# A prologue remade: maxima over partitions by TensorE and VectorE, row 0's keys, values and attention output kept on chip, weight loads issued earlier

## The chip, the cores and the metric

The kernel runs on one core of a Trainium2 chip. The core has five engines with queues of their own: TensorE (PE in the profile, its weight loads PEld), VectorE (DVE), ScalarE (ACT), GpSimd (POOL) and SyncE (SP), which here issues every DMA. An engine takes the instructions of its queue in order and waits on semaphores. The metric is the device time of one execution in microseconds; less is better.

## What is computed

A gated cross-attention block and a gated feed-forward block over x of 8 rows (the batch), 512 tokens each, 512 wide:

```
x = x + tanh(g_x) * xattn(layernorm(x), ctx, mask)       # 16 heads of 32
x = x + tanh(g_f) * ffn(layernorm(x))
xattn: q = h Wq' + bq;  k, v = ctx Wk' + bk, ctx Wv' + bv   (ctx: 8 x 64 x 512)
       p = softmax(clip(q k' / sqrt(32), +-50), masked)     # over 64 context tokens
       layernorm(clip(rs, 0, 0.3) * ((p v) Wo' + bo)) * gamma + beta
ffn:   gate = silu(bit(x, gate_w) + gate_b);  val = bit(x, val_w) + val_b   # 512 -> 2048
       bit(gate * val, out_w) + out_b                                       # 2048 -> 512
bit(x, w): x rounded to 8 bits per token (scale 127 / max|x|),
           w rounded to -1, 0, 1 times mean|w|
```

## The kernel before, in words

**Rows and the body.** The kernel works row by row, each row in NT = 4 tiles of 128 tokens. The function `body(b, prev, ffn, att, pre)` exists once for each engine and is run in lockstep for b = -1 (called FIRST), 0, a hardware loop over 1 to 5, 6 and 7. In one body an engine does the FFN of row b, the attention of row b + 1 (called a) and the first layernorm of row b + 2 (called c), interleaved over t = 0 to 3 and, inside, over n (or i) = 0 to 3, the four 512-wide columns of the FFN. The order of the instructions is written out by hand in these bodies; nothing is planned by a program. For b = -1 there is no FFN: t = 0 makes the queries of row 0, t = 1 the scores and exponentials, t = 2 the products of probabilities and values (`weighted`, PV) and the attention output, t = 3 the output projection (`project`) and the update of x of the first tile. The FFN of row 0 begins with `gate_val(0, 0)` in body 0, right after `project` of the second tile.

**The prologue** is what runs ahead of these bodies. Five matrices are loaded (context, Wk, Wv, Wq, Wo), transposed on PE through four PSUM banks used in turn (`product`, bank n % 4; n counts 12 copied by ACT, 8 of Wq and Wo split into a float16 high and low part by `highs` on ACT and `lows` on DVE, and 8 for keys and values), and the keys and values of all eight rows are made by 8 products (L1727) of float32. The number of the product in turn decides which copy has to free its bank. DVE adds the biases (L1414, L1416), cleans the results of NaN and too large values by five operations (`clean`, L1343 to L1347), and takes their maxima. The first layernorm of row 0's four tiles is in `xa` (two places), and its output is transposed on PE (`first_h_transpose`, L1520) and split in `first_h_high` and `first_h_low`.

**Scales.** Queries, keys, values, Wq and Wo are scaled to float16 by five numbers, each the largest of all 128 partitions. DVE makes the maximum within a partition (`amax1`), GpSimd takes it over the partitions (`largest_of_all`, `partition_all_reduce`, L696), and DVE makes the scale (`scale_up`, L1356 and L1357), to which `highs`, the key parts and `values_up` are bound.

**DRAM.** The scaled keys (high and low) are stored in `k_dram`, the values in `v_dram`; SP waits for both stores and then loads the keys (8 DMAs) and the values (2 DMAs) of a row into `kcur` and `vcur`, row 0 included. The attention output of a tile is written to `c_tok`, split by `c_high` on ACT (L863) and `c_low` on GpSimd (L656), and transposed by a DMA (`c_T`, L464) in order to be the weights of `project` (L1576). In the same way the layernorm output of rows 1 to 7 is split by `h_high` (L780) and `h_low` (L651) and transposed by a DMA (`h_T`, L457), always through `both16[0]`, so that each tile waits for the DMA of the one before.

**Weights.** gate_w (weight 0), val_w (1) and out_w (2) are loaded in four chunks of 1 MB. ACT sums their absolute values (`sum_abs`, L744), DVE adds up (`weight_sum`, L1020), PE sums over the partitions (`weight_total`, L1490), DVE makes the scale (`weight_scale`), ACT or DVE rounds (`round_w` L750, `weight_round` L1035), DVE clips (`weight_clip` L1044, or L1036), PE transposes eight groups (`weight_transpose`, L1512), ACT and DVE copy four each or ACT all eight (`weight_copy`, L756 and L1056). Gate is clipped in the prologue and transposed in body -1 at t = 0; val is summed at t = 0 and 1, rounded and clipped around t = 2 and transposed at t = 3; out is done at t = 2 and in body 0. `projection_scales` (L1325 to L1339, DVE) is at the start of t = 3, ahead of the statistics (L1145) of the projected tile. The bias `bo`, which it makes, is the last product of `project`.

**Queue order around the change.** PE in body -1: `query` 0 to 3 with the gate transposes between, the eight scores, PV 0 and 1, `weight_total(1)`, PV 2 and 3, `project(0, 0)`, then all eight val transposes. GpSimd in the prologue: two roots of the layernorm, maxima 0 and 1, two roots, maximum 2, the three bias parts, maximum 3, a root, maximum 4. SP: Wq and Wo, 11 tables, the biases, tiles 2 and 3 of row 0 when the tile before them is transposed (L540), gate chunks, val chunk 0, val 1 and 2 when the 12 products are made, biases in DRAM, keys of row 0, val chunk 3, values.

## Time and profile before

| | |
|---|---|
| median of 3 runs | 789.41 us (789.35 to 790.25) |
| the profiled execution | 790.48 us, its span 788.6 us |
| PE busy | 706.3 us (90%), 4214 matmuls |
| DVE busy | 627.2 us (80%) |
| ACT busy | 531.9 us (67%) |
| GpSimd busy | 315.9 us (40%) |
| mean granted TensorE clock | 0.965 |

Times in the trace are counted from the first instruction. A busy share is an average over the whole: the first 160 us and the rest are very different kernels. The granted clock is a share of 2.4 GHz; 0.5 is the level of 1.2 GHz, and a value between is a stretch with both. In a timeline line the bracket gives how long the engine had been idle before, and the instruction whose end let it go on; "issue" is idle time with no releaser in the profile.

### The profile page before, as it was taken

How to read it: one execution, taken by the hardware profiler on the slowest of the kernel's cores; microseconds unless marked ns; L12 is line 12 of the kernel's file. 1: busy time of each engine (PE TensorE's matmuls, PEld its weight loads, DVE VectorE, ACT ScalarE, POOL GpSimd, SP SyncE). 2: the span in 40 equal slices, each digit the busy share in tenths (PEclk: the TensorE clock that was granted, in tenths of full speed). 3: DMA queues.
4: the chain of work that ended last, by engine and by line, in shares of the span. 5: the costliest groups of instructions: out<-in, count | busy, mean ns of one | idle time of the engine just before them, and what ended most of it. 6: DMA issues, size and time to landing. Idle time of an engine off the chain costs nothing.

```text
span 788.6 us, 13489 instructions
## 1 busy us (share of the span) xinstructions
PE 706.3 (90%) x4214; PEld 337.3 (43%) x4214; DVE 627.2 (80%) x1297; ACT 531.9 (67%) x691; POOL 315.9 (40%) x485
## 2 busy tenths in 40 slices
PE   4586755778999999999999999999999999999997
PEld 4342332333444444444444444444444544454443
DVE  6787959389777987798779877987788787778885
ACT  3356866676856885679567865796579657856554
POOL 5100133332455345444454445444634552354340
PEclk9798786799999999999999999999999999999999
DMA  8482276511354426432643354335433543243412
GB/s 293 136 319 84 87 225 138 138 29 41 82 118 96 100 57 133 96 81 69 126 103 80 83 119 105 76 80 120 112 73 80 112 103 67 55 81 81 95 41 67
DMA packets 181182, 82.36 MB, mean 104 GB/s; under 512 B 160262, under 2 KB 160518, under 8 KB 180507
## 3 DMA queue, kind: packets, MB, share of 16 engines
q1 hardware_dynamic: 181146, 81.93, 42.5%
q8 instruction: 18, 0.29, 0.2%
q14 instruction: 18, 0.14, 0.1%
HBM read 39.41 MB, written 10.51 MB: 63 GB/s over the span
## 4 chain that ended last, share of the span: by engine, by line
PE 44%; DVE 29%; issue 10%; ACT 7%; DMA 6%; POOL 3%; SPq 0%; DVEq 0%; POOLq 0%; ACTq 0%
PE psum L1576 17%; PE psum L1542 12%; PE psum L1567 7%; DMA arena<-arena 4%; DVE psum L1106 2%; PE psum L1546 2%; ACT arena L853 2%; DVE delta L1164 1%; DVE stats L1145 1%; DVE arena L1111 1%; DVE stats L1061 1%; DVE xmax L1191 1%; DVE delta L1173 1%; DVE stats L1179 1%; PE psum L1603 1%
## 5 line engine op out<-in xcount | busy, mean ns | idle before, releaser
L1542 PE MATMUL psum<-ternary,xqT 128*128 128x512 f16 x1024 | 260.3, 381 | 3.6 <-DVE xqT L1136 2.5
L1542 PEld LDWEIGHTS psum<-ternary,xqT 128*128 128x128 f16 x1024 | 98.0, 98 | 122.9 <-issue 5.7
L1567 PE MATMUL psum<-ternary,arena 128*128 128x512 f16 x496 | 121.6, 379 | 1.7 <-DMA arena<-arena 1.7
L612 POOL TENSOR_TENSOR rstd<-var_e,minus_half 128x1 f32<-128x1 f32 x64 | 39.8, 623 | 200.3 <-DVE var_e L1157 109.9
L790 ACT ACTIVATE arena<-psum,dequant 128x512 f32<-128x512 f32 x128 | 86.5, 680 | 47.2 <-PE psum L1546 47.1
L1576 PE MATMUL psum<-wo_hi,arena 128*128 128x512 f16 x256 | 84.8, 394 | 9.2 <-DMA arena<-arena 8.2
L1576 PE MATMUL psum<-arena,wq_hi 128*128 128x512 f16 x256 | 77.9, 386 | 7.7 <-ACT arena L844 6.8
L1119 DVE TENSOR_REDUCE hmax<-arena 128x1 f32<-128x1024 f32 x64 | 77.6, 1213 | 0.8
L798 ACT ACTIVATE arena<-arena,round_c,hscale 128x1024 f32<-128x1024 f32 x62 | 73.6, 1237 | 2.1 <-DVE hscale L1131 2.0
L1546 PE MATMUL psum<-bias_parts,inv_rows 128*128 128x512 bf16 x192 | 73.0, 380 | 0.0
L830 ACT ACTIVATE arena<-arena,round_c 128x1024 f16<-128x1024 f32 x62 | 70.9, 1144 | 0.3
L651 POOL TENSOR_TENSOR arena<-arena 128x512 f16<-128x512 f32 x28 | 39.1, 1398 | 76.7 <-ACT arena L780 70.0
L1567 PEld LDWEIGHTS psum<-ternary,arena 128*128 128x128 f16 x496 | 46.5, 98 | 54.5 <-issue 3.8
L1106 DVE SCALAR_TENSOR_TENSOR psum<-psum,dequant,valb_b 128x512 f32<-128x512 f32 x64 | 48.2, 753 | 18.8 <-PE psum L1542 18.8
L1111 DVE TENSOR_TENSOR arena<-psum,arena 128x512 f32<-128x512 f32 x64 | 44.3, 692 | 13.3 <-ACT arena L790 11.7
L1114 DVE SCALAR_TENSOR_TENSOR arena<-psum,dequant,arena 128x512 f32<-128x512 f32 x64 | 46.3, 745 | 9.5 <-ACT arena L790 9.0
L1576 PE MATMUL psum<-wo_lo,arena 128*128 128x512 f16 x128 | 50.4, 393 | 0.0
L1576 PE MATMUL psum<-arena,wq_lo 128*128 128x512 f16 x128 | 49.3, 385 | 0.0
L1623 PE MATMUL psum<-vcur,arena 128*64 128x66 f32 x1024 | 39.5, 235 | 10.1 <-DVE arena L1219 4.1
L1145 DVE BATCH_NORM_STATS2 stats<-psum 128x6 f32<-128x512 f32 x32 | 22.3, 696 | 31.6 <-PE psum L1576 31.6
L853 ACT ACTIVATE arena<-psum,scur 128x512 f32<-128x512 f32 x64 | 46.5, 774 | 1.3 <-PE psum L1604 0.8
L806 ACT ACTIVATE arena<-x_both,round_c,xscale 128x512 f32<-128x512 f32 x32 | 26.1, 815 | 29.4 <-DVE xscale L1201 29.2
(192 smaller groups left out, 1286.1 us busy)
## 6 DMA issues: line engine op xcount, KB each, us to landing
arena<-in_x SPq DMA_DIRECT2D x64, 256.0 KB, 2.8
out<-arena SPq DMA_DIRECT2D x31, 256.0 KB, 2.3
arena<-in_L_ffn_gate_w SPq DMA_DIRECT2D x4, 1024.0 KB, 10.3
arena<-in_L_ffn_out_w SPq DMA_DIRECT2D x3, 1024.0 KB, 7.9
ternary<-in_L_ffn_val_w SPq DMA_DIRECT2D x2, 1024.0 KB, 10.7
kcur<-k_scratch SPq DMA_DIRECT2D x64, 32.0 KB, 2.2
arena<-arena SPq DMA_TRANSPOSE x106, 3.0
ternary<-in_ctx SPq DMA_DIRECT2D x1, 1024.0 KB, 5.5
```

What stands on the lines that cost most here:

```text
L790: A.activation(gs[:, t % 2, n * CW:(n + 1) * CW], psG[n % 2], ACT.Silu, scale=dequant[:, t, 0:1]).then_inc(silu_done.sem, 1)
L798: A.activation(gs[:, t % 2, cols], gs[:, t % 2, cols], ACT.Identity, scale=hscale[:, t:t + 1], bias=round_c[:, 0:1]).then_inc(hq_ready.sem, 1)
L830: A.activation(hid16[:, cols], gs[:, t % 2, cols], ACT.Identity, bias=round_c[:, 2:3]).then_inc(h16_ready.sem, 1)
L853: A.activation(probs[:, j, :], psA[(j + 1) % 2][:], ACT.Exp, scale=scur[:, 0:1], bias=scur[:, 1:2]).then_inc(p_ready.sem, 1)
L1106: V.scalar_tensor_tensor(out=psV[n % 2], in0=psV[n % 2], scalar=dequant[:, t, 1:2], in1=valb_b[:, n * CW:(n + 1) * CW], op0=ALU.mult, op1= ...
L1111: V.tensor_tensor(part, psV[n % 2], part, ALU.mult).then_inc(hid_ready.sem, 1)
L1114: V.scalar_tensor_tensor(out=part, in0=psV[n % 2], scalar=dequant[:, t, 1:2], in1=part, op0=ALU.mult, op1=ALU.mult).then_inc(hid_ready.sem, 1)
L1119: V.tensor_reduce(hmax[:, t, h:h + 1], gs[:, t % 2, h * F // 2:(h + 1) * F // 2], AX, ALU.max, apply_absolute_value=True).then_inc(hm_read ...
L1542: ins = M.matmul(ps[:], xqT[:, t % 2, k, :], w[:, k, cols], start=(k == 0), stop=(k == KC - 1 and not biased))
L1546: ins = M.matmul(ps[:], inv_rows[:, t % 2, :], bias_parts[:, at:at + CW], start=False, stop=True)
L1567: ins = M.matmul(psO[:], hidT[t % 2][:, k, :], wo2[:, k, :], start=(k == 0), stop=(k == FC - 1))
L1576: ins = M.matmul(ps[:], lhsT, rhs, start=(n == 0), stop=(n == len(pairs) - 1))
```

## The change

Maxima over partitions: `largest_of_all` goes from GpSimd's queue. For each of the five numbers PE transposes the column `amax1[:, n]` into a row of a PSUM bank (`largest_in_a_row`), DVE takes the maximum of that row (`row_max`), and PE spreads it over the partitions by a product with ones (`largest_to_all`). The places of these in the queues are in the diff. Row 0: its four x tiles have four places of their own (`x0`), its keys and values are copied to `kcur` and `vcur` from SBUF, and its attention output is transposed on PE (`first_c_transpose`), split by ACT and DVE (`c_high`, `first_c_low`) without `c_tok` in float16 or a DMA. Key biases go from DVE to ACT. Gate loads and val chunks 0 and 1 are issued without waits. Gate's clips go from the prologue to the end of t = 0, its rounding to ACT's t = 0, its transposes to the end of t = 1; `weight_sum(1)` and `weight_total(1)` go to the end of the prologue and t = 0; val's rounding and clips and `projection_scales` go from t = 2 and 3 to the end of t = 1, before the PV products; the first four groups of val transposes go ahead of `project(0, 0)`. In all rows `h_high`, `h_low` and `h_T` take turns between the two places of `both16`.

```diff
+        x0 = [xa[:, 0, :], xa[:, 1, :], room(4)[:, 0:D], room(4)[:, D:2 * D]]
...
+        row_bank, all_max = psT[0:1, P:2 * P], psT[:, 0:5]
...
             def load_keys(row):
-                wait_alone(sp, s_met_sp, sc_done, row - 1, NPAIR)
+                if row is not FIRST + 1:
+                    wait_alone(sp, s_met_sp, sc_done, row - 1, NPAIR)
+                keys = k_cut.rearrange("p two (m b t) -> p (two m) b t", m=KC, b=B) if row is FIRST + 1 else k_dram
                 for i in range(HPC):
                     for q in range(2):
                         e = i % 2
                         head = HD * (2 * q + e)
                         sp.dma_start(kcur[HD * i:HD * (i + 1), q::2, e * T:(e + 1) * T],
-                                     k_dram[head:head + HD, :, row, :]).then_inc(k_loaded.sem, 16)
...
+                    if b is FIRST and t == 1:
+                        normed_x(c, 2)
                         sp.wait_ge(s_wtr, W_GROUPS)
                         for i in range(W_CHUNKS - 1):
                             load_w(2, i)
...
-                    if pre and t in (1, 2):
+                    if pre and t in (1, 2) and not (b is FIRST and t == 1):
...
-            sp.wait_ge(s_kv, 1)
-            sp.dma_start(k_dram.rearrange("p n b t -> p (n b t)"),
-                         k_cut.rearrange("p two n -> p (two n)")).then_inc(s_kvd, 16)
-            sp.wait_ge(s_kvd, K_STORED)
-            sp.wait_ge(s_zero, 3)
-            load_keys(0)
             sp.wait_ge(s_pe, N_ACT + N_QO + N_KV)
             load_w(1, 3)
+            sp.wait_ge(s_zero, 3)
+            sp.wait_ge(s_kv, 1)
+            load_keys(0)
+            sp.dma_start(k_dram.rearrange("p n b t -> p (n b t)"),
+                         k_cut.rearrange("p two n -> p (two n)")).then_inc(s_kd, 16)
             sp.wait_ge(s_kv, 2)
-            sp.dma_start(v_dram.rearrange("(r p) n -> p r n", p=P), blocks(v_all)).then_inc(s_kvd, 16)
-            sp.wait_ge(s_kvd, K_STORED + 16)
+            for e in range(2):
+                sp.dma_start(vcur[e * T:(e + 1) * T, :, e * HD:(e + 1) * HD],
+                             v_all[0:T, 0:D].rearrange("p (j e d) -> p j e d", e=2, d=HD)[:, :, e, :]
+                             ).then_inc(v_loaded.sem, 16)
+            sp.dma_start(v_dram.rearrange("(r p) n -> p r n", p=P), blocks(v_all)).then_inc(s_vd, 16)
...
-            ln1_root(0, 1)
-            wait(pool, rs1, 0, 2)
-            largest_of_all(0)
-            largest_of_all(1)
-            pool.wait_ge(s_amax, 2)
-            ln1_root(0, 2)
-            ln1_root(0, 3)
-            wait(pool, rs1, 0, NT)
-            largest_of_all(2)
-            pool.wait_ge(s_amax, 3)
+            for t in range(NT):
+                ln1_root(0, t)
             bias_to_parts()
-            pool.wait_ge(s_bpart, PARTS)
-            largest_of_all(3)
-            pool.wait_ge(s_amax, 4)
             ln1_root(1, 0)
-            wait(pool, rs1, 1, 1)
-            largest_of_all(4)
-            pool.wait_ge(s_amax, 5)
...
+                        if b is FIRST and t == 0:
+                            round_w(0, n)
...
+                        if b is FIRST:
+                            for i in range(W_CHUNKS // 2):
+                                round_w(1, i)
+                            for g in range(W_GROUPS // 2):
+                                weight_copy(0, g)
...
-            sum_abs(0, 0)
...
+            for m in range(KC):
+                i = N_ACT + N_QO + m
+                act.wait_ge(s_pe, i + 1)
+                A.activation(kv_raw[:, (m // 2 + 1) % 2, m % 2 * D:(m % 2 + 1) * D], bank[i % SETUP_BANKS],
+                             ACT.Identity, bias=bk_c[:, m:m + 1]).then_inc(s_kraw, 1)
+                if m % 2:
+                    first_h_high(2 + m // 2)
+            for c in range(W_CHUNKS):
+                sum_abs(0, c)
+            for c in range(W_CHUNKS - 1):
+                sum_abs(1, c)
...
-                    if b is FIRST and t == 3:
-                        projection_scales()
-                        weight_clip(1, 1)
...
-                        for i in range(NPAIR // 2):
+                        for i in range(NPAIR // 4):
                             bound(i)
+                        projection_scales()
+                        for i in range(NPAIR // 4, NPAIR // 2):
+                            bound(i)
+                        for i in range(W_CHUNKS // 2, W_CHUNKS):
+                            weight_round(1, i)
+                        for i in range(W_CHUNKS // 2):
+                            weight_clip(1, i)
                     if b is FIRST and t == 0:
                         q_low(a, KC - 1)
...
                     if b is FIRST and t == 0:
                         values_up()
+                        for i in range(W_CHUNKS):
+                            weight_clip(0, i)
+                        weight_scale(1)
+                    if b is FIRST and t == 1:
                         dve.wait_ge(s_wcopy, W_GROUPS // 2)
-                        dve.wait_ge(s_kvd, K_STORED)
+                        dve.wait_ge(s_kd, 16)
+                        wait(dve, k_loaded, 0, 16 * 2 * HPC)
                         for g in range(W_GROUPS // 2, W_GROUPS):
...
+            x_stats(0, 2)
+            row_max(1)
+            x_stats(0, 3)
             scale_up(1)
             lows(0, wq_hi, wq_lo)
             first_h_low(0)
+            for t in range(2, NT):
+                x_shift(0, t)
             lows(1, wo_hi, wo_lo)
             first_h_low(1)
...
+                    row_max(2)
                 if i == KC - 2:
                     first_h_low(3)
-                    weight_sum(0)
                 if i == KC:
+                    row_max(3)
+                if i == KC + 2:
+                    weight_scale(0)
                     scale_up(3)
                     then(V.tensor_scalar(down_s[:], amax[:, 2:3], amax[:, 3:4], 2.0 * D, ALU.mult, ALU.mult))
                     V.tensor_scalar(att_scale[:], att_scale[:], down_s[:, 0:1], None, ALU.mult).then_inc(s_const, 1)
...
-                    weight_scale(0)
+                if i == KC:
+                    weight_sum(0)
             dve.wait_ge(s_vmax, KC // 2)
             V.tensor_reduce(amax1[:, 4:5], vmax[:, 0:KC // 2], AX, ALU.max).then_inc(s_amax1, 1)
+            dve.wait_ge(s_khi, 1)
+            V.scalar_tensor_tensor(out=k_cut[:, 1, :], in0=kT_all, scalar=up[:, 3:4], in1=k_cut[:, 0, :],
+                                   op0=ALU.mult, op1=ALU.subtract).then_inc(s_kv, 1)
+            x_stats(1, 0)
+            row_max(4)
+            q_low(0, 0)
+            q_low(0, 1)
+            x_shift(1, 0)
+            weight_sum(1)
...
+            def largest_in_a_row(n):
+
+                if n:
+                    pe.wait_ge(s_up, n)
+                pe.wait_ge(s_amax1, n + 1)
+                M.transpose(row_bank, amax1[:, n:n + 1], eye[:]).then_inc(s_amaxT, 1)
+
+            def largest_to_all(n):
+
+                pe.wait_ge(s_rmax, n + 1)
+                M.matmul(all_max[:, n:n + 1], ones[0:1, :], row_max_at[:, n:n + 1], start=True,
+                         stop=True).then_inc(s_amax, 1)
...
                             wait(pe, c_ready, a, NT)
+                        if b is FIRST and t == 3:
+                            pe.wait_ge(s_c0_lo, NT)
+                            for g in range(SETUP_BANKS):
+                                weight_transpose(1, g)
...
                     if b is FIRST and t == 3:
-                        for g in range(W_GROUPS):
+                        for g in range(SETUP_BANKS, W_GROUPS):
                             weight_transpose(1, g)
...
-                            if b is FIRST and i == 1:
-                                weight_total(1)
+                            if b is FIRST and i:
+                                first_c_transpose(i - 1)
...
-                        if b is FIRST and t == 0:
-                            if i == 2:
-                                pe.wait_ge(s_free_dve, N_QO + N_KV)
-                            for g in ((), (), (0, 1), range(2, W_GROUPS))[i]:
-                                weight_transpose(0, g)
+                        if b is FIRST and (t, i) == (0, 1):
+                            largest_in_a_row(4)
+                            largest_to_all(4)
+                            weight_total(1)
...
+                    if b is FIRST and t == 1:
+                        pe.wait_ge(s_free_dve, N_QO + N_KV - KC)
+                        for g in range(W_GROUPS):
+                            weight_transpose(0, g)
+                    if b is FIRST and t == 2:
+                        first_c_transpose(NT - 1)
...
+            largest_in_a_row(0)
+            largest_to_all(0)
+            largest_in_a_row(1)
+            largest_to_all(1)
...
                 product(projected(lambda k: wkT[:, k, m * P:(m + 1) * P], lambda k: ctxT_all[:, k, :]))
                 if m % 2:
                     first_h_transpose(2 + m // 2)
+                if m == 1:
+                    largest_in_a_row(2)
+            largest_to_all(2)
...
                 product(projected(lambda k: ctxT_all[:, k, r * P:(r + 1) * P], lambda k: wvT[:, k, :]))
-                if r == 0:
-                    weight_total(0)
+            largest_in_a_row(3)
+            largest_to_all(3)
+            weight_total(0)
```

## Rows read from the trace of the kernel before

**Rows 1.** windows: stretch, length, busy us of PE, PEld, DVE, ACT, POOL; PEclk, DMA share, GB/s.

```profile
65.20:95.00 29.80, 17.87 (x112) 9.22 (x111) 26.77 (x37) 24.68 (x25) 3.85 (x5) 0.83 0.24 80
...
95.00:131.40 36.40, 19.01 (x159) 10.10 (x159) 27.62 (x50) 22.85 (x27) 10.85 (x9) 0.72 0.69 184
...
300.00:380.80 80.80, 79.02 (x482) 36.62 (x481) 66.73 (x146) 58.09 (x78) 38.59 (x58) 1.00 0.44 97
...
77.00:82.00 5.00, 4.86 (x12) 1.64 (x12) 4.83 (x8) 4.86 (x7) 2.15 (x1) 0.55 0.37 126
...
142.00:147.00 5.00, 5.00 (x15) 1.66 (x12) 0.42 (x1) 1.77 (x3) 1.07 (x1) 0.56 0.54 169
```

**Rows 2.** waits of DVE, first 131.4 us: total, times, longest.

```profile
DVE amax L1356 <- POOL amax L696: 9.8, 2, 5.3
...
DVE wsum L1020 <- ACT valb_b L744: 7.4, 2, 5.1
```

**Rows 3.** timeline 28 to 65 us: start, length; maxima on GpSimd and the products.

```profile
33.99 7.03 PE L1727 MATMUL psum<-ternary 128*128 128x512 f32 x16
...
40.25 0.21 DVE L1401 TENSOR_SCALAR amax<-bq_max,amax 128x1 f32<-128x1 f32 x1
...
48.64 0.38 POOL L696 PARTITION_ALL_REDUCE amax<-amax  x1 [9.55 <-issue]
...
54.62 10.55 PE L1727 MATMUL psum<-ternary 128*128 128x512 f32 x24
```

**Rows 4.** timeline 60 to 92 us: DVE's work on keys and values.

```profile
60.84 1.29 DVE L1416 TENSOR_TENSOR arena<-psum,delta 128x512 f32<-128x512 f32 x2
...
72.73 2.35 DVE L1453 SCALAR_TENSOR_TENSOR ternary<-ternary,up 128x2048 f16<-128x2048 f32 x1
...
86.04 0.69 DVE L1343 TENSOR_SCALAR ternary<-arena 128x1024 f32<-128x1024 f32 x1
...
90.70 1.22 DVE L1457 TENSOR_REDUCE vmax<-ternary 128x1 f32<-128x1024 f32 x1
```

**Rows 5.** timeline 69 to 87 us: ACT's rounding and one query.

```profile
69.73 6.05 ACT L750 ACTIVATE arena<-arena,round_c,wrec 128x2048 f32<-128x2048 f32 x3
...
85.00 0.78 ACT L844 ACTIVATE arena<-psum,bq_c,down_q 128x512 f32<-128x512 f32 x1 [0.97 <-DVE arena L1087]
...
86.44 0.62 ACT L848 CAST arena<-arena 64x512 f16<-64x512 f32 x1
```

**Rows 6.** timeline 78 to 130 us: DVE's work on the weights and scales.

```profile
78.43 4.62 DVE L1044 TENSOR_SCALAR arena<-arena 128x2048 f32<-128x2048 f32 x4
...
96.56 2.48 DVE L1056 TENSOR_SCALAR ternary<-psum 128x1024 f16<-128x1024 f16 x4
...
115.69 2.07 DVE L1036 TENSOR_SCALAR ternary<-ternary 128x2048 f32<-128x2048 f32 x1
...
119.95 1.23 DVE L1036 TENSOR_SCALAR ternary<-ternary 128x2048 f32<-128x2048 f32 x1
...
123.19 0.15 DVE L1325 TENSOR_TENSOR rs_down<-amax 128x1 f32<-128x1 f32 x1
...
129.25 2.18 DVE L1044 TENSOR_SCALAR arena<-arena 128x2048 f32<-128x2048 f32 x1
```

**Rows 7.** timeline: the first two products of probabilities and values.

```profile
105.48 3.63 PE L1623 MATMUL psum<-vcur,arena 128*64 128x66 f32 x64 [3.75 <-DVE arena L1208]
```

**Rows 8.** timeline 126 to 159 us: the way into the FFN of row 0.

```profile
126.73 0.60 ACT L863 CAST x_both<-arena 128x512 f16<-128x512 f32 x1
...
140.55 0.83 ACT L806 ACTIVATE arena<-x_both,round_c,xscale 128x512 f32<-128x512 f32 x1
...
147.13 0.70 DVE L1145 BATCH_NORM_STATS2 stats<-psum 128x6 f32<-128x512 f32 x1 [4.53 <-PE psum L1576]
...
151.37 0.69 DVE L1061 BATCH_NORM_STATS2 stats<-arena 128x6 f32<-128x512 f32 x1 [3.54 <-DMA arena<-in_x]
...
158.58 0.78 ACT L844 ACTIVATE arena<-psum,bq_c,down_q 128x512 f32<-128x512 f32 x1 [2.73 <-PE psum L1576]
```

216 lines of the change are left out of this document (111 added, 105 removed).

## The prediction, made before the changed kernel was run

> **What bounds the kernel now.** I read the windows view first. A row in the middle of the loop takes 80.8 us, of which TensorE (PE) is busy 79.0 [rows 1]; the change can win or lose only in the prologue, up to the first gate product of row 0. There PE is far from full: between 65.2 and 131.4 us VectorE (DVE) is busy 54.4 of 66.2 us, PE 36.9 [rows 1], so DVE's queue sets the pace. DVE's waits come next: 9.8 us in two waits for GpSimd's maximum over partitions, 7.4 us for ScalarE's (ACT) sums of the weights [rows 2]. The timeline gives the rest. The eight key and value products run from 34.0 to 65.2 us; three take 10.55 us [rows 3], 3.5 each, so 28 of these 31 us are PE's own work.
>
> The profiled execution took 790.48 us (span 788.6 and 1.9 around it), 1.07 above the median of 789.41. I sum against 790.48 and take 1.1 off.
>
> **Stage 1, to the first product.** The all-reduce on GpSimd lasts 0.38 us but follows the input written at 40.5 us only at 48.6 [rows 3]. In its place stand a transpose, a DVE maximum of one row and a product, nowhere shown; bounds 0.3 us (two 0.15 us steps) and 2 us (one 128x1024 maximum, 1.22 [rows 4], and waits); I take 0.9, nearest to the small steps. The first scale is there some 4 us sooner, at 24.3, and `highs(0)` starts. But `lows(0)` now stands behind two tiles' statistics, `row_max(1)` and `scale_up(1)`, at 27.2, and takes 2.7; then a low part (0.7) and the shifts of tiles 2 and 3 (0.3), whose two norms on ACT (0.8 each) stand before `highs(1)`. ACT starts that at 32.3, gives the first of four parts at 33.0, DVE frees its bank at 33.8, and the first product starts at 33.8 against 34.0 [rows 3]. Gain: none, since what was sooner is spent on work put in front.
> The Trainium skill (VectorE: DVE Perf Modes, "Why `tensor_reduce` can't reduce along partition axis") says to use GpSimd for reductions over partitions. By that and the 0.38 us, the five exchanged reductions would cost 5 x 0.5 = 2.6 us more on the path than the old ones. The row shows 8 us from input to result, so the trace doesn't agree, and the sum needs neither.
>
> **Stage 2, products.** 33.8 + 28 + 1.7 for two tile transposes and two small steps = 63.5. The key biases move from DVE to ACT (2.8 us less on DVE). DVE gets the first two keys' tiles at 41.5, does a low part and a row (0.9) and the clean with its maximum (4.66 + 1.22 [rows 4]): 48.9; a wait of 0.6 for PE's second tile, a scale 0.7 and a low part 0.7: 50.9; the second clean and maximum and a small reduction: 57.0; the value biases 1.3 [rows 4]: 58.3. There `row_max(3)` waits for a transpose queued on PE behind all four value products: 63.7. So 5.4 us of DVE idle take the place of the longer of the two old waits on GpSimd [rows 2]; what is late next is the values' chain, and it waits for PE's 28 us, which nothing here shortens.
>
> **Stage 3, values, DVE alone.** Two cleans of 4.66 each, two maxima of 1.22, the second pair of bias adds 1.29, the low part of the keys 2.35 [rows 4], then 1.2 for statistics, 2.8 for two `q_low`, and 3.0 of small steps: 21.9. `weight_sum(1)` is at 85.6. The four clips (4.62 [rows 6]) have moved behind.
>
> **Stage 4, queries 2 and 3.** PE's queue has `largest_in_a_row(4)`, `largest_to_all(4)` and `weight_total(1)` between query 1 and query 2. The last waits for DVE's 85.6, so query 2 starts at 85.7; before it ran from 77 to 82 [rows 1]. PE has then done almost nothing for 7 us, as before, when the query ran at a granted clock of 0.55, the level of 1.2 GHz, in 4.9 us [rows 1]: done 90.6. ACT: query 2 (0.78 + 2 x 0.62), one `round_w` (6.05/3), query 3 [rows 5] = 6.1, so 96.7, and `q_low(3)` 1.4: scores at 98.1. DVE is idle about 9.8 us here. What is late next is all of its work behind.
>
> **Stage 5, DVE before the attention products.** `values_up` 1.7, four clips 4.6, scale 0.6, statistics, root on GpSimd and shift 2.0, four bounds 2.5, two roundings with their clips 2 x 2.5 (1.23 the clip [rows 6]), two clips 2.4, four copies 2.5 [rows 6], and `projection_scales`. That took 6.06 from 123.19 to 129.25, with GpSimd subtracting beside it. While GpSimd subtracted, the clip of 1.23 took 2.07 [rows 6]. Now GpSimd has no `c_low`; I take 4.4 (bounds 4.0 and 6.1), nearest to its steps added up. Sum 25.7: 123.8. The four PV products waited only for the bounds, 105.5 [rows 7]; the second now waits for the last copy, 123.8. This is the price of putting the val weights and the projection scales before the attention.
> The Trainium skill (GPSIMD Engine Reference, "Key points") says GpSimd shares its SBUF interfaces with VectorE. By that the 4.4 holds only while GpSimd rests. By the bare row the sum would be 1.6 us longer.
>
> **Stage 6, attention.** Two PV products take 3.63 [rows 7]. Behind the last weight copy stand one PV (1.8), the statistics and first output (2.1, one of them beside it), then for each of four tiles a PV or an output, transposes, a copy of 0.60 [rows 8] and a low part. Transposes and low part are not in the trace in this place; bounds 0.4 and 1.0 each, and I take 0.65 and 0.7, nearest to the copy. As three engines take turns, a tile comes every 1.8 to 2.1 us: the last high copy is done 8.6 us after the last weight copy, 132.4, its low part 133.1. Before, the last high copy ended at 127.3 [rows 8]. The DMA transposes that it removes held ACT and PE, while DVE worked behind them on what is now done earlier; so their going gives only what stage 5 has already taken. GpSimd's four `c_low` become DVE's four low parts, 2.8 us, of which only the last lies on the path, counted.
>
> **Stage 7, to the FFN of row 0.** ACT has the same list behind the last high copy: three sums, a copy, four weight copies, a norm, two weight copies, rounding. That took from 127.33 to 141.38 [rows 8]: 14.05. Now 132.4 + 14.05 = 146.5. The other branch, four weight transposes 2.0, the projection 3.0 at 2.4 GHz and DVE's 7.3 of statistics, gives 133.1 + 12.3 = 145.4, which ACT's list covers with 0.3 us (rounding starts at 145.7). Then transposes 0.7 and the second projection: its 13 products ran at a granted clock of 0.56 [rows 1], done at 147.1 [rows 8], 5.0 us behind the xq transposes. PE had waited over 2 us for the rounding, and does so again: done at 152.4, 5.3 late.
> Part of it is given back. PE then has two gate/val chunks and two queries, 42 products at half the slow ones' 0.43 us and small steps, 9.6; it took 11.4, until ACT read query 1 at 158.6 [rows 8]. DVE had stood 3.5 us for the x tile of row 2 [rows 8]; its load now comes about 2 us later, behind `h_low` on GpSimd and the DMA transpose in SP's queue, and DVE finds it ready. So query 1 is read at 152.4 + 9.6 = 162.1: **3.5 us late**.
>
> **Edits with one answer.** In the loop `h_high(3)` no longer waits for a DMA transpose, but `h_low(3)` stands behind `update_resid` on GpSimd and the wait was 0.2 us: 0, bounds -0.2 and 0.1 x 6 rows. The gate and val loads start about 9 us sooner, past no other queue than SP's; ACT sums them only from 50 us on, behind the key biases: 0, at most 2 us where ACT comes sooner. Keys and values of row 0 from SBUF: eight and two DMAs are issued as before, in SP's queue behind the wait for `s_kv`; the keys' low part is ready at 81, they land by 89, and scores start at 98: 0. The stores now stand behind them and are wanted only at 121: 0. Out weights are loaded when the gate transposes are done, at 118, and wanted at 132: 0, or up to 2 us if the three take 14.
>
> **Sum:** 790.5 + 3.5 = 794.0 in the profiled execution's terms, so **793.0** as a median.
>
> **Rivals.**
> *A. DVE's list runs without the two waits on PE's queue (faster).* For: the work of DVE is hardly larger, and the old waits on GpSimd and ACT (9.8 + 7.4 [rows 2]) do go. If query 2 starts by 77 us and `q_low(3)` follows DVE's own order, stage 4 costs no idle: 793.0 - 9.8 = 783.2; half of it 788. It decides itself at query 2: below 80 us the kernel is faster. Against: `weight_total(1)` is in front of it in PE's queue, and its input needs 21.9 us of DVE.
> *B. The clock gives it back.* More transposes and PV products on PE might keep 2.4 GHz for query 2 and the second projection: 4.9 to 2.6 and 5.2 to 2.9, 4.6 together: 788.4, no difference. Against: PE is idle 7 us before the one and over 2 before the other, and both went slow so before [rows 1].
> *C. Slower still.* The first products start behind 1.5 us of idle with PE just slow: 2.1 us if they stay slow; the first projection at 1.2 GHz: 2.4. Together 797.5.
> *D. Nothing is reached of it*, as PE's products cover stages 1 and 2 and the attention waits for the weights in both orders by other names: 789.4.
>
> **Chances.** 0.2% is 1.6 us, about what a measurement of this kernel can tell from no change. Forecast 0.42, C 0.12, A 0.28, B 0.12, D 0.06. A is faster, B and D the same, forecast and C slower: with some of the forecast's spread handed over, faster 0.30, same 0.17, slower 0.53. The forecast's own range is 789.5 to 796.5 (the replacement steps 5 x 1.1 upward where not hidden, the scales 1.7). The range for 8 in 10 is 783.5 to 798, from A's full size to C.
>
> **What would show it.** Right: first product near 34; DVE idle about 5 us before the reduction of one row near 58; query 2 starting near 86 at about 0.55; the second PV near 124; DVE idle in the 90s; second projection done near 152; 80.8 per row as before. Wrong: query 2 before 80, no DVE idle between 58 and 64, projections at full clock, or a loop row that is not 80.8.

## The result and the profile after

The changed kernel took **795.24 us** (median of 4 runs, 793.55 to 795.75), the kernel before 789.83 (4 runs, 789.35 to 790.62): a ratio of **1.0064, 95% interval 1.0046 to 1.0082**. It is 0.6% slower, clear of the noise. The forecast was 793.0; the profiled execution took 793.55 us (span 791.7) against 790.48 (788.6) before.

| | before | after |
|---|---|---|
| median | 789.83 us | 795.24 us |
| profiled execution, its span | 790.48, 788.6 us | 793.55, 791.7 us |
| PE busy | 706.3 us | 711.3 us |
| DVE busy | 627.2 us | 626.2 us |
| GpSimd busy | 315.9 us | 305.9 us |

The windows of the changed kernel, which answer to [rows 1] (stretch, length, busy us of PE, PEld, DVE, ACT, POOL; PEclk, DMA share, GB/s), cut at the stages of the prediction:

```profile
34.00:63.70 29.70, 28.57 (x76) 12.97 (x75) 19.77 (x39) 17.97 (x23) 0.00 (x0) 1.00 0.58 206
63.70:85.60 21.90, 10.78 (x35) 4.83 (x36) 19.07 (x34) 12.69 (x12) 0.99 (x3) 0.72 0.19 57
85.60:98.00 12.40, 7.28 (x26) 2.59 (x25) 4.94 (x8) 9.64 (x11) 0.97 (x1) 0.78 0.21 86
98.00:124.00 26.00, 12.93 (x128) 8.11 (x128) 24.46 (x41) 14.13 (x15) 2.88 (x3) 0.70 0.47 156
...
133.00:152.40 19.40, 14.00 (x96) 7.94 (x97) 6.97 (x20) 17.37 (x20) 8.52 (x15) 0.74 0.40 112
300.00:380.80 80.80, 79.02 (x481) 36.60 (x480) 66.75 (x145) 57.89 (x79) 38.48 (x59) 1.00 0.43 98
```

The last line is the loop row: PE 79.02 us busy of 80.8, to the hundredth what it was [rows 1]. All of the loss that the profiled executions show is in the prologue. From 34.0 to 63.7 PE is full, from 98 to 124 DVE is full (24.46 of 26.00), and between them, from 85.6 to 98.0, DVE works 4.94 of 12.40 us: there nothing is full but the row of engines waiting for each other. DVE's waits of the first 160 us show the same, total, times and longest (before, [rows 2]):

```profile
DVE arena L1097 <- ACT arena L849: 9.4, 2, 6.8
DVE stats L1156 <- PE psum L1622: 9.4, 2, 4.9
DVE row_max L1383 <- PE psum L1530: 5.5, 1, 5.5
```

The 9.8 us for GpSimd's maxima and the 7.4 for the sums are gone. In their place stand 9.4 us for queries 2 and 3 (L849 is the second half of ACT's query) and 5.5 us for a maximum whose transpose is queued on PE behind the value products. The timeline of the same kernel (start, length, engine, line; in the bracket the idle time before and what ended it), at the points named in the prediction:

```profile
23.65 0.16 DVE L1389 RECIPROCAL up<-amax 128x1 f32<-128x1 f32 x1
...
32.89 7.10 PE L1798 MATMUL psum<-ternary 128*128 128x512 f32 x16 [1.11 <-DVE wo_lo L1400]
...
62.23 0.28 DVE L1383 TENSOR_REDUCE row_max<-psum 1x1 f32<-1x128 f32 x1 [5.47 <-PE psum L1530]
...
83.39 0.15 DVE L1027 TENSOR_REDUCE wsum<-wsum 128x1 f32<-128x4 f32 x1
...
84.04 1.01 PE L1622 MATMUL psum<-arena,wq_hi 128*128 128x512 f16 x2
...
90.29 0.69 DVE L1097 TENSOR_TENSOR arena<-arena 64x512 f16<-64x512 f32 x1 [6.75 <-ACT arena L849]
...
95.80 0.61 PE L1650 MATMUL psum<-arena,kcur 128*128 128x512 f16 x1 [5.04 <-DVE arena L1098]
...
117.11 2.18 DVE L1051 TENSOR_SCALAR extra<-extra 128x2048 f32<-128x2048 f32 x1
...
131.97 0.58 ACT L861 CAST arena<-psum 128x512 f16<-128x512 f32 x1 [1.13 <-PE psum L1681]
...
138.17 0.70 DVE L1156 BATCH_NORM_STATS2 stats<-psum 128x6 f32<-128x512 f32 x1 [4.89 <-PE psum L1622]
...
145.75 0.83 ACT L805 ACTIVATE arena<-x_both,round_c,xscale 128x512 f32<-128x512 f32 x1
...
152.51 0.70 DVE L1156 BATCH_NORM_STATS2 stats<-psum 128x6 f32<-128x512 f32 x1 [4.49 <-PE psum L1622]
...
153.79 0.69 DVE L1072 BATCH_NORM_STATS2 stats<-arena 128x6 f32<-128x512 f32 x1 [0.57 <-DMA arena<-in_x]
...
161.72 0.78 ACT L845 ACTIVATE arena<-psum,bq_c,down_q 128x512 f32<-128x512 f32 x1 [1.91 <-PE psum L1622]
```

Read it against [rows 8]: the last high copy comes at 131.97 where it came at 126.73, the rounding at 145.75 for 140.55, the statistics of the second projection at 152.51 for 147.13, each 5.2 to 5.4 us late. Then DVE waits 0.57 us for the x tile where it waited 3.54 before, and query 1 of row 1 is read at 161.72 in place of 158.58: 3.1 us late, and so it stays.

### The profile page after: what moved, and what is told of

Read it like the earlier page. It is cut to its first block, busy times and chain, and to the rows that moved or that the text cites. A ratio compares the mean times of both kernels' runs of the same rounds, so it can differ in the third digit from the quotient of the medians.

```text
span 791.7 us, 13515 instructions
## 1 busy us (share of the span) xinstructions
PE 711.3 (90%) x4245; PEld 342.5 (43%) x4245; DVE 626.2 (79%) x1302; ACT 532.6 (67%) x695; POOL 305.9 (39%) x476
## 4 chain that ended last, share of the span: by engine, by line
PE 49%; DVE 28%; issue 9%; ACT 7%; DMA 3%; POOL 3%; DVEq 0%; POOLq 0%; ACTq 0%; SPq 0%
PE psum L1622 18%; PE psum L1588 12%; PE psum L1613 7%; PE psum L1798 4%; PE psum L1592 2%; DVE psum L1117 2%; DMA arena<-x_both 2%; ACT arena L854 2%; DVE stats L1156 1%; DVE delta L1175 1%; DVE xmax L1202 1%; DVE stats L1190 1%; DVE delta L1184 1%; PE psum L1670 1%; PE psum L1650 1%
## 5 line engine op out<-in xcount | busy, mean ns | idle before, releaser
L629 POOL TENSOR_TENSOR rstd<-var_e,minus_half 128x1 f32<-128x1 f32 x64 | 39.9, 624 | 208.5 <-DVE var_e L1168 116.1
L1622 PE MATMUL psum<-wo_hi,arena 128*128 128x512 f16 x256 | 83.1, 386 | 1.0 <-issue 1.0
L623 POOL TENSOR_TENSOR rstd<-var_e,minus_half 128x1 f32<-128x1 f32 x32 | 18.1, 564 | 90.4 <-DVE var_e L1080 90.4
L845 ACT ACTIVATE arena<-psum,bq_c,down_q 128x512 f32<-128x512 f32 x32 | 24.8, 774 | 32.8 <-PE psum L1622 24.7
```

Of the source, the lines that this page charges most:

```text
L1622: ins = M.matmul(ps[:], lhsT, rhs, start=(n == 0), stop=(n == len(pairs) - 1))
```

## The experiments

Every ratio is to the kernel before, run beside each group of experiments (its medians were 788.64, 788.64, 788.20 and 787.90 us, so ratios are compared and not medians; 0.1% is 0.8 us). Each kernel had 5 to 12 runs. The first four edit the changed kernel, the others what came out best of them.

### 1. The two places in PE's queue

The forecast put most of its loss on one order, `weight_total(1)` ahead of query 2 on PE, and it saw a second, `largest_in_a_row(3)` behind all value products. Each was moved alone, then both.

First, behind query 3:

```diff
                         if b is FIRST and (t, i) == (0, 1):
                             largest_in_a_row(4)
+                        if b is FIRST and (t, i) == (0, NCH - 1):
                             largest_to_all(4)
                             weight_total(1)
```

> The changed kernel with largest_to_all(4) and weight_total(1) moved on TensorE's queue from between query 1 and query 2 to behind query 3. Theory (the wait of TensorE's queue for VectorE's weight_sum(1) is on the path): query 2 starts as soon as query 1 is copied, near 78 us instead of 84, is set then by ScalarE, and the scores start about 3.9 us sooner (near 92 instead of 95.8); the second projection is done 3 to 4 us sooner, the whole is about 3 us faster than the changed kernel (ratio to the kernel before near 1.003). Rival (VectorE's list is long enough that the wait only moves, or ScalarE's rounding sets the pace anyway): within 0.5 us of the changed kernel, ratio 1.006.

Measured: 790.05 us, ratio 1.0016 (1.0007 to 1.0025): 0.48% of the time is gone, three quarters of the loss. Query 2 starts at 78.78 in place of 84.04.

Second, the transpose for the fourth maximum between the value products:

```diff
             for r in range(KC):
                 product(projected(...))
+                if r == 1:
+                    largest_in_a_row(3)
-            largest_in_a_row(3)
             largest_to_all(3)
```

> The changed kernel with largest_in_a_row(3) queued on TensorE behind the second value product instead of behind the fourth. Theory (the 5.5 us in which VectorE waits at row_max(3) is the queue's doing): that wait falls under 0.5 us, VectorE is 5 us ahead up to weight_sum(1) (near 78 instead of 83.4), query 2 starts near 78.5, the second projection is done near 147.5, and the time is 3 us or more under the changed kernel (ratio near 1.002). Rival (TensorE's 28 us of products bound this stretch whatever the queue's order, since value biases and queries wait for them): VectorE waits for the products instead, under 1 us gained, ratio 1.006.

Measured: 788.86 us, ratio 1.0004 (0.9994 to 1.0014). The wait of 5.5 us is gone from DVE's list and all behind it comes 5 us sooner.

> Both orders of the two runs before together. Theory (two separate waits in one queue, additive until ScalarE's query and rounding list sets the pace): scores start about 9 us sooner than in the changed kernel (near 87), second projection done near 143.5, time 6 to 9 us under the changed kernel, so 2 to 4 us under the kernel before: ratio 0.995 to 0.998. Rival (one wait hides the other): no better than the better one of the two alone, ratio 1.002.

Measured: **784.9 us, ratio 0.9948 (0.9935 to 0.9962)**. The timelines of the three kernels, at the statistics of the first projection (138.17 in the changed kernel). The first alone (where a bracket says "remote", the profile names no instruction; at the same place it names PE's projection in the changed kernel):

```profile
87.99 0.69 DVE L1097 TENSOR_TENSOR arena<-arena 64x512 f16<-64x512 f32 x1 [2.76 <-ACT arena L849]
...
135.70 0.70 DVE L1156 BATCH_NORM_STATS2 stats<-psum 128x6 f32<-128x512 f32 x1 [4.89 <-remote]
```

The second alone:

```profile
133.21 0.70 DVE L1156 BATCH_NORM_STATS2 stats<-psum 128x6 f32<-128x512 f32 x1 [4.89 <-remote]
```

Both:

```profile
32.89 8.80 PE L1799 MATMUL psum<-ternary 128*128 128x512 f32 x16 [2.12 <-DVE wo_lo L1400]
...
88.04 0.61 PE L1650 MATMUL psum<-arena,kcur 128*128 128x512 f16 x1 [7.08 <-DVE arena L1098]
...
131.25 0.70 DVE L1156 BATCH_NORM_STATS2 stats<-psum 128x6 f32<-128x512 f32 x1 [6.53 <-remote]
```

Scores start at 88.04, where the changed kernel had 95.80. The profiled executions of the first kernel and of both have a slow start: their first 16 products take 8.80 us, those of the changed kernel and of the second 7.10 (see the section on the hardware). Without these 1.7 us the statistics of the first alone would be 4.2 us sooner than the changed kernel's, and those of both 8.6, which is what the ratios say (3.8 and 9). The second projection's statistics came at 146.01 with both, and not near 143.5 as expected. That profiled execution took 786.88 us, 2 us above its median, and where the experiments below compare with its times, this is in them. What follows: three steps on PE of 0.3 to 0.6 us each (the transpose of the fourth maximum, the last `largest_to_all` and `weight_total(1)`), late by their place in a queue and not by their work, made a change that is worth 0.5% into one that costs 0.6%. Together the places cost 1.16%, some 9 us. Rival A of the prediction, DVE's list without the two waits on PE's queue, is this kernel.

### 2. Is it the first projection or ACT's list that sets the rounding?

```diff
                             pe.wait_ge(s_c0_lo, NT)
-                            for g in range(SETUP_BANKS):
-                                weight_transpose(1, g)
...
-                        for g in range(SETUP_BANKS, W_GROUPS):
+                        for g in range(W_GROUPS):
                             weight_transpose(1, g)
```

> The changed kernel with all eight groups of val transposes behind project(0, 0) again, instead of four ahead of it. Theory (ScalarE's list behind the last high copy, not the projection, sets when x of row 0 is rounded): the first projection is done 1.8 us sooner (136.3 instead of 138.1), its statistics too, but the rounding stays within 0.3 us of 145.75 and the time within 0.5 us of the changed kernel. Rival (the projection and VectorE's statistics set it): 1.5 to 1.8 us faster.

Measured: 794.6 us, ratio 1.0078 (1.0063 to 1.0093), the changed kernel's within the intervals. Its timeline:

```profile
132.45 0.58 ACT L861 CAST arena<-psum 128x512 f16<-128x512 f32 x1 [1.14 <-PE psum L1681]
...
146.24 0.83 ACT L805 ACTIVATE arena<-x_both,round_c,xscale 128x512 f32<-128x512 f32 x1
```

13.8 us from the last high copy to the rounding, as in the changed kernel (145.75 less 131.97) and as before [rows 8]. The edit alone doesn't decide it, since it hardly made the projection sooner: its statistics start 6.1 us behind the last high copy in place of 6.2, as the projection ran at a granted clock of 0.72 in that stretch, where behind the transposes it had 1.00. What decides is ACT's own list: in these 13.8 us ACT is busy 13.6, in either order and in the kernel before. The rival, that PE's transposes hold the projection and with it the end, doesn't fit that for this kernel.

The same edit on the kernel with both orders:

> The kernel with both orders (784.9 us), with all val transposes behind the first projection, the same edit that moved nothing on the changed kernel (1.0078 against 1.0064). Theory: there ACT's list behind the last high copy set the rounding; with both orders ACT's list ends at about the time DVE's statistics of the projected tile do (rounding at 138.65, ACT's second pair of copies behind it), and the first projection starts 3 us after the last low part (124.7) since four groups of transposes stand before it. Without them its statistics come near 128.5 in place of 131.25 and the rounding 1 to 3 us sooner: 782 to 784, ratio 0.991 to 0.9945. Rival: ACT's copies, which then begin 3 us later, set the rounding: 784.5 to 786, ratio 0.9945 to 0.997.

Measured: 784.17 us, ratio 0.9938 (0.992 to 0.9955). Its statistics of the first projection come at 128.23 in place of 131.25, its rounding at 135.91 in place of 138.65, but both start from a high copy that was 1.3 us sooner for another reason (see the section on the hardware). From the high copy to the rounding it is 13.8 us here and 15.2 with both orders (123.41 to 138.65), where ACT stands 1.1 us at 135.7 for a shift that DVE makes behind the statistics of the projection: in that kernel the transposes do hold the end, by 1.4 us. The ratio is 0.001 better than that of both orders and their intervals overlap, so the gain in time is not settled.

### 3. What each part of the change is worth, with the orders mended

In each of the next four, one part of the change is undone in the kernel with both orders (0.9948).

**Maxima.** All five maxima over partitions by GpSimd again:

```diff
-            row_max(0)
...
+                G.partition_all_reduce(amax[:, n:n + 1], amax1[:, n:n + 1], P,
+                                       bass.bass_isa.ReduceOp.max).then_inc(s_amax, 1)
```

> The kernel with both orders (784.9 us, 0.9948 of the kernel before), with the five maxima over partitions given back to GpSimd's all-reduce, in the places of the kernel before; PE's and DVE's steps for them go. It prices the first part of the change alone. Theory: only the first scale is wanted at once. It came 4 us later by GpSimd (input at 40.5 and result at 48.6 for the third maximum of the kernel before), and stage 1 spends at most what is put in front of it; the later four maxima have a value product, a clean of 4.66 us or queries behind their input. So 785 to 787, ratio 0.995 to 0.997: the exchanged maxima are worth at most 2 us. Rival: the 9.8 us that DVE waited for GpSimd before come back in full, since nothing else is there to hide them: 793 to 795, ratio about 1.006.

Measured: 795.47 us, ratio **1.0083** (1.0068 to 1.0098). My theory fell by five times its size, and the rival's number was nearly right (793 to 795); but its mechanism was not. In the timeline DVE waits only 2.5 us for an all-reduce. The rest comes from the two small operations that stand behind it in GpSimd's queue:

```profile
25.42 0.72 POOL L713 PARTITION_ALL_REDUCE amax<-amax  x2 [6.05 <-issue]
...
37.53 1.12 POOL L623 TENSOR_TENSOR rstd<-var_e,minus_half 128x1 f32<-128x1 f32 x2 [11.39 <-issue]
38.15 0.21 DVE L1109 TENSOR_SCALAR shift<-mv,rstd 128x1 f32<-128x1 f32 x1 [6.27 <-POOL rstd L623]
...
38.40 1.52 ACT L780 ACTIVATE arena<-arena,shift,rstd 128x512 f32<-128x512 f32 x2 [9.28 <-DVE shift L1109]
...
39.82 2.40 ACT L982 ACTIVATE wo_hi<-psum,up 128x512 f16<-128x512 f32 x4
...
41.43 8.83 PE L1794 MATMUL psum<-ternary 128*128 128x512 f32 x16 [7.47 <-DVE wo_lo L1415]
```

The variances of tiles 2 and 3 are written by 28.4 (L1100), yet the two roots of 0.55 us run at 37.5, 11.4 us after the all-reduces; shifts, norms and then Wo's high parts stand behind them, and the first product comes at 41.43 in place of 32.89: 8.5 of the 8.8 us between the two profiled executions (795.71 and 786.88). So a new theory: the maxima are not dear, the order in which the change puts the norms of tiles 2 and 3 **ahead** of Wo's high parts is, once GpSimd has to go from the one kind of work to the other. The test moves shifts and norms back to where the kernel before had them:

```diff
             first_h_high(0)
-            for t in range(2, NT):
-                norm(0, t)
             highs(1, wo_hi)
...
+            for t in range(2, NT):
+                norm(0, t)
             for m in range(KC):
...
             first_h_low(0)
-            for t in range(2, NT):
-                x_shift(0, t)
             lows(1, wo_hi, wo_lo)
```

> The kernel with both orders and GpSimd's maxima (795.5 us, ratio 1.0083), with the shifts and norms of x tiles 2 and 3 moved back to their place before the change: behind Wo's high and low parts. Theory: of the 10.6 us that GpSimd's maxima cost there, 8.5 arise in one place. The two roots of tiles 2 and 3 ran on GpSimd at 37.5 us, 11.4 us after the all-reduces; DVE waited 6.3 us for them, ACT 9.3, and Wo's high parts stood behind the norms, so the first product came at 41.4 in place of 32.9. With the norms behind, nothing of the first product waits for a root: it starts near 33, and the kernel takes 785 to 788, ratio 0.995 to 0.999. Rival: the all-reduces are dear in every place (a later one stands in the path of the first key's scale or of the values): the time stays above 792, ratio over 1.004.

Measured: 784.6 us, ratio 0.9946 (0.9928 to 0.9964). 1.4% are back. Its timeline:

```profile
33.01 7.03 PE L1794 MATMUL psum<-ternary 128*128 128x512 f32 x16
...
37.87 1.12 POOL L623 TENSOR_TENSOR rstd<-var_e,minus_half 128x1 f32<-128x1 f32 x2 [11.75 <-DVE amax L1448]
```

The roots are as late as ever (37.87; the maximum that the bracket names is no input of theirs, and in the run before they started at 37.53 with that maximum at 45.91), but what stands behind them is now wanted only by the third key product. And the same move with the change's own maxima:

> The kernel with both orders (784.9 us), maxima by PE and DVE as in the change, with the same move: shifts and norms of x tiles 2 and 3 behind Wo's high and low parts. It tests stage 1 of the prediction: the first scale was there 4 us sooner, and what was sooner was spent on work put in front. Theory: 0.33 us of shifts, 1.52 of norms and the 2.5 that ACT waited for the shifts no longer stand ahead of Wo's high parts; the first product starts near 30.6 in place of 32.9 and all behind it, bound by PE's products, follows: 782 to 783.5, ratio 0.991 to 0.993. Rival: DVE's and ACT's work behind the first product (tables, norms, key biases) is then late and gives it back: ratio 0.994 to 0.996.

Measured: 783.28 us, ratio 0.9926 (0.9909 to 0.9943); first product 1.9 us sooner, at 31.01, and the first projection's statistics 3.0 sooner, at 128.28 for 131.25. The first 16 products took 7.03 us here and 8.80 in the profile of both orders, so not all of the 3.0 is the move's:

```profile
31.01 7.03 PE L1799 MATMUL psum<-ternary 128*128 128x512 f32 x16
...
128.28 0.70 DVE L1156 BATCH_NORM_STATS2 stats<-psum 128x6 f32<-128x512 f32 x1 [6.54 <-PE psum L1622]
```

So the maxima by PE and DVE are worth 2.0 us in first products (33.01 to 31.01) and about 0.2% in time (the intervals of 0.9946 and 0.9926 overlap) where nothing urgent stands behind a root, and 1.35% (1.0083 against 0.9948) where the norms stand in the change's own place. The Trainium skill (VectorE: DVE Perf Modes, "Why `tensor_reduce` can't reduce along partition axis") sends such a reduction to GpSimd; here the way over PE is the quicker in both orders, though in one of them by an amount that can hardly be measured.

**Val's rounding, clips and the projection scales**, which stage 5 called the price of the change, behind the second PV product again:

```diff
                     if b is FIRST and t == 1:
-                        projection_scales()
...
-                        for i in range(W_CHUNKS // 2, W_CHUNKS):
-                            weight_round(1, i)
-                        for i in range(W_CHUNKS // 2):
-                            weight_clip(1, i)
...
+                        if b is FIRST and t == 2 and n in (1, 2):
+                            weight_round(1, n + 1)
...
                         first_c_low(NT - 1)
+                        for i in range(W_CHUNKS // 2):
+                            weight_clip(1, i)
+                        projection_scales()
```

> The kernel with both orders, with what stage 5 of the prediction calls its price moved back behind the second attention product: the two roundings of val (2.5 us each) between the tiles of the attention, its two clips and the projection scales (4.4 us) behind the last low part. 12 us of DVE's work then stand no longer ahead of the second PV product, which should start near 110 in place of 115.1. Theory A, stage 5 as written: the second PV product sets the end, and the kernel gains up to 5 us: 780 to 782, ratio 0.989 to 0.991. Theory B: DVE's list up to the last clip of val is equally long in either order, and PE's four val transposes ahead of the first projection wait for its end (124.8 us); then the first projection's statistics stay near 131 and the time within 1.5 us of 784.9: ratio 0.993 to 0.997. I take B.

Measured: 787.67 us, ratio 0.9988 (0.9979 to 0.9998): neither. It is 0.4%, 3 us, worse. Its timeline:

```profile
113.21 0.59 ACT L861 CAST arena<-psum 128x512 f16<-128x512 f32 x1 [4.78 <-PE psum L1681]
...
123.16 0.58 ACT L861 CAST arena<-psum 128x512 f16<-128x512 f32 x1 [3.52 <-PE psum L1681]
...
127.20 0.59 PE L1558 MATMUL psum<-eye,extra 128*128 128x128 f16 x4 [4.07 <-DVE arena L1051]
...
134.18 0.70 DVE L1156 BATCH_NORM_STATS2 stats<-psum 128x6 f32<-128x512 f32 x1 [2.85 <-remote]
```

The first high copy comes at 113.21 for 118.29, as theory A says; but the roundings between the tiles take the gain away, and the last comes at 123.16 for 123.41, as B says. What B missed is that the clips then stand behind the last low part, and PE's transposes behind the clips: 127.20 in place of 124.8. The order that stage 5 charged with a price is the better one.

**Keys and values** of row 0 through DRAM again (only SP's queue: store, wait, load):

> The kernel with both orders, with row 0's keys and values stored to DRAM first and loaded from there, as in the kernel before; only SP's queue changes. Theory: the keys' low part is ready near 77 us and scores start at 88, so a store of 2 to 3 us and eight loads of 5 us are nearly hidden; values are wanted 18 us after their scale. 784.5 to 786.5, ratio 0.994 to 0.997: this part of the change is worth nothing. Rival: the store is slow beside the weight loads in the same DMA engines, the scores wait for it: 2 to 5 us more, and the gate copies of DVE, which wait for the same store, come later.

Measured: 785.24 us, ratio 0.9958 (0.9945 to 0.9971), against 0.9948. By the ratios this is 0.8 us, within the intervals and so not to be told from nothing, as the prediction said of this edit.

**Attention output** of row 0 split by ACT and GpSimd and transposed by DMA again:

```diff
-                    attend = att and t == 2 and b is not FIRST
+                    attend = att and t == 2
...
-                            if b is FIRST and i:
-                                first_c_transpose(i - 1)
```

> The kernel with both orders, with row 0's attention output again split by ACT and GpSimd and transposed by four DMAs, in place of PE transposes, ACT copies and DVE low parts. It prices the third part of the change alone. Theory: before, the first two DMA transposes took 3.8 and 3.4 us in turn beside 3 MB of out weights, and the third copy waited for the first of them 7.7 us (rows of the timeline from 112.7 to 124.2); a tile pair costs about 10 us instead of 3.5. The last high copy then ends near 130 in place of 124.0, ACT's list behind it is as long as before: 4 to 6 us more, 789 to 791, ratio 1.000 to 1.003. Rival: DVE saves four low parts (2.8 us), and the end is set by DVE's and PE's val work as much as by the attention: within 1.5 us of 784.9, ratio below 0.997.

Measured: 788.9 us, ratio 1.0002 (0.9992 to 1.0013): 0.54% or 4 us dearer, as the theory had it. The high copies of its timeline, one for each tile:

```profile
117.53 0.62 ACT L862 CAST arena<-arena 128x512 f16<-128x512 f32 x1 [8.77 <-DVE arena L1221]
...
122.43 0.62 ACT L862 CAST x_both<-arena 128x512 f16<-128x512 f32 x1 [3.56 <-DMA arena<-x_both]
...
125.42 0.62 ACT L862 CAST arena<-arena 128x512 f16<-128x512 f32 x1 [2.38 <-DMA arena<-arena]
...
129.52 0.62 ACT L862 CAST x_both<-arena 128x512 f16<-128x512 f32 x1 [3.48 <-DMA arena<-x_both]
...
143.35 0.83 ACT L803 ACTIVATE arena<-x_both,round_c,xscale 128x512 f32<-128x512 f32 x1
```

12 us for four tiles where PE's transposes need 5.1 (118.29 to 123.41), and from the second on each waits for a DMA; the rounding is 4.7 us later than with both orders. That DVE is free of four low parts doesn't help.

### 4. All four orders

> The change with all four orders: largest_to_all(4) and weight_total(1) behind query 3, largest_in_a_row(3) between the value products, shifts and norms of tiles 2 and 3 behind Wo's parts, all val transposes behind the first projection. Theory: the last two act in different stages and should add. The norms gave 1.6 us of medians (783.28 against 784.9, first product about 1.9 us sooner), the transposes 0.7 (784.17), with the first projection's statistics 3 us sooner than in the first profile but part of it given back at the rounding. Together 781 to 783, ratio 0.9895 to 0.9925. Rival: both shorten the same stretch, in which another branch (ACT's copies of val behind the high copies) then stands last: no better than the norms alone, 783 to 784, ratio 0.992 to 0.994.

Measured: **781.88 us, ratio 0.9918 (0.9902 to 0.9934)**, the fastest of this study and 1.45% under the changed kernel by the two ratios. First product and first projection:

```profile
31.11 7.03 PE L1797 MATMUL psum<-ternary 128*128 128x512 f32 x16
...
126.62 0.70 DVE L1156 BATCH_NORM_STATS2 stats<-psum 128x6 f32<-128x512 f32 x1 [4.79 <-PE psum L1622]
```

The rival (no better than the norms alone, 0.992 or more) isn't excluded by the ratios: the interval of 0.9926 overlaps. In the profiles, both with first products of 7.03 us, the second projection's statistics come at 140.48 against 141.56 with the norms alone, so the last move gives about 1 us there.

## Why the prediction was right, and where its size was off

**Direction and mechanism.** Slower, because queries 2 and 3 wait for `weight_total(1)`, its input waits for 21.9 us of DVE, and what it delays is only partly given back: this is what the timeline shows and what the first experiment took away.

**Stage 1.** First scale at 24.3 forecast, 23.81 measured; first product 33.8 against 32.89. The maximum, 0.9 us taken from neighbours: DVE's 0.28 (L1383), with PE's 0.27 and 0.38 before and behind it, so 1.1 with the waits (20.71 to 21.79). Its size didn't matter: the scale stands on DVE behind Wo's own maximum, which ends at 23.55. "What was sooner is spent on work put in front" holds: taking it from the front gave 1.9 us (31.01).

**Stage 2.** Idle 5.4 us before the reduction of one row, at 63.7; measured 5.47, at 62.23. The second experiment shows what I had not drawn from it: I called it a wait in the place of an old one and gave it no gain if it went, since PE's products are 28 us whatever happens. But the transpose could go between two products, and 0.6% go with it. As an opening the stage was overlooked; and that its idle time fits to 0.1 us is in part luck, since both ends came early, DVE at 56.8 for 58.3 and PE's transpose at 62.2 for 63.7. (My 48.9 after the first clean should read 48.3 by its own terms.)

**Stage 3.** 21.9 us forecast; 21.2 measured (62.23 to 83.39). The terms that I listed add up to 22.4.

**Stage 4.** Query 2 at 85.7 forecast, 84.04 measured. DVE's idle time 9.8 forecast, 9.4 measured. I had it slow throughout (granted 0.55, 4.9 us); it began slow (1.01 us for two products) and turned fast, at a granted clock of 0.66 over all, done after 4.1.

**Stage 5.** Scores at 95.80, the second PV at 122.87: 27.1 us for the 25.7 forecast. The mis-sized terms are the four clips, 5.58 us in place of 4.6, with a GpSimd subtraction of 1.31 us beside the first of them, and the two of val, 3.4 in place of 2.4, one of them 2.18 beside a subtraction (it ends 1.1 us behind the subtraction, and a clip alone takes 1.2); the scales took the 4.4 forecast. The Trainium skill (GPSIMD Engine Reference, "Key points") says that the two engines share interfaces to SBUF: the trace agrees, with 2.18 us for a clip that takes 1.21 alone, and I had reckoned with it for the scales only. The word "price" was wrong: by experiment 3 the other order is 3 us dearer.

**Stage 6.** From the last weight copy (122.81) to the last high copy (132.55) 9.7 us, for 8.6. So scores came 2.3 us early, stage 5 took 1.4 longer and stage 6 1.1, and the three errors cancelled: 132.55 measured for 132.4. That is luck, and the good hits of stage 7 rest on it. **Stage 7.** Rounding at 145.75 for 145.7, the second projection's statistics at 152.51 for 152.4, query 1 at 161.72 for 162.1.

**The size.** Forecast: 3.5 us late at query 1 of row 1, of 5.3. The trace shows 3.1 there, of 5.4, and the profiled executions differ by 3.1: 793.55 us for the 794.0 of my sum. By medians it is 5.4 us, and the forecast of 793.0 is 2.2 short. The mis-sized term is thus the step from the profiled execution to the median. I took 1.1 us off, since the profiled execution of the kernel before was that much above its median; that of the changed kernel is 1.7 below its own, and its other three runs took 794.98, 795.49 and 795.75 us. What makes them longer is open, as only one execution has a profile. Two places are known where the same work takes longer in some profiled executions. One is rival C's first term, that the first products run partly at half the clock, which I gave 12% and 2.1 us: in the changed kernel's profile they didn't (16 products in 7.10 us), in five other kernels whose program up to there is nearly the same they did (8.75 to 8.83 us, 8.80 in the fence of both orders, 1.7 us more). The other is the stretch from the rounding to the second projection's statistics. Two kernels that differ in SP's queue alone show it (stretch, length, busy us, PEclk as above). Both orders:

```profile
138.65:146.01 7.36, 6.22 (x18) 2.50 (x20) 0.43 (x2) 4.77 (x6) 5.02 (x11) 0.54 0.63 140
```

Keys and values through DRAM:

```profile
137.57:143.48 5.91, 4.76 (x18) 2.12 (x20) 0.43 (x2) 4.78 (x6) 5.05 (x11) 0.71 0.52 133
```

The granted clock is 0.54 in the one and 0.71 in the other, and the difference 1.45 us. The changed kernel took 6.76 us for this stretch at 0.56. Which of the two the three longer runs had, if either, is not shown.

**The rivals.** A, as a statement on this kernel, was wrong: query 2 started at 84. Its number, 783.2, is near what the mended kernel gives (784.9). B: PE was granted more than I took in stage 4 (0.66 for 0.55), and hardly more in the second projection (0.58 in its last 5.2 us). C: the first half of it may be part of the longer runs, as said; the first projection ran at a granted 1.00. D fell.

## What to carry to other kernels

When a small step is moved to an in-order engine, its place in that queue can cost more than its work: one instruction of 0.3 us behind 7 us of products cost 5 us, and one wait for a late sum in front of an urgent query about 4 more. Ask of each moved step what is queued behind it, and whether it can go one place further back or between two long ones. And price a part of a change in the order in which it will run: the same exchange of maxima was worth 0.2% in one order and 1.35% in another.

## What the runs showed of the hardware

**GpSimd between two kinds of work.** Four lines of the kernel with both orders and GpSimd's maxima:

```profile
46.33 0.38 POOL L713 PARTITION_ALL_REDUCE amax<-amax  x1 [7.68 <-DVE amax L1450]
46.78 0.21 POOL L721 CAST bias_cut<-bias_left 128x32 bf16<-128x32 f32 x1
...
53.98 1.28 POOL L724 TENSOR_TENSOR bias_left<-bias_left,bias_cut 128x32 f32<-128x32 f32 x1 [6.99 <-issue]
...
91.93 0.48 POOL L713 PARTITION_ALL_REDUCE amax<-amax  x1 [5.88 <-issue]
```

In this kernel and in the one with the norms behind, an all-reduce behind a TENSOR_TENSOR starts 5.9 to 6.3 us after it (6.9 behind a CAST), and the next TENSOR_TENSOR behind an all-reduce 6.9 to 7.4 us after GpSimd's last work (11.4 and 11.75 the first time), with nothing to wait for that the profile shows; a CAST or a COPY follows an all-reduce at once. Where GpSimd had stood idle for 7.68 us in front of the all-reduce, it started 0.2 us after its input. In the kernel before, the same gaps are longer, 7.1 to 9.6 us. The reading that fits these rows is that the change between the two kinds costs, that it can pass in idle time, and that it is charged to whichever operation comes first after it; no run tests it alone, and what sets its length is open. In the kernel before I had read the 8 us from input to result [rows 3], and had not asked what the next small operation pays.

**The clock at the start.** The first 16 float32 products take 7.03 to 7.11 us in some executions and 8.75 to 8.83 in others, at a granted clock of 1.00 and 0.81 to 0.82 from 33 to 42 us, so part of them at 1.2 GHz. Where it was 8.8, PE had been idle for 2.0 to 2.2 us before them (7.47 with GpSimd's maxima); where that was 1.1 to 1.5 us, as in the changed kernel, it was 7.1, and with the norms behind, without idle time in front, 7.03. Two profiled executions of the same program up to there (both orders; the transposes behind the projection) differ in it, 2.12 us idle and 8.80 against 1.10 and 7.11. What makes the idle time differ in the same program is not shown. With the second place, between rounding and second projection (5.87 to 7.47 us in eight kernels that order it alike), two stretches can thus move a profile by some 1.5 us each, and experiments that differ by less than 0.2% can't be told apart by one profile each.
